# Layer-1 attention with queries made turned and kept in DRAM, their rotary halves exchanged by transfers

**Trace summary.** One profiled execution on the slowest core, in us unless ns is written; L12 is line 12 of the kernel. 1 busy time (PEld: TensorE's weight loads), 2 busy tenths in 40 slices (PEclk: granted clock), 3 DMA queues, 4 the chain that ended last, 5 costly groups with the idle time before them and its releaser, 6 DMA issues. The chain is left out here.

```text
span 1439.9 us, 25117 instructions
## 1 busy us (share of the span) xinstructions
PE 1354.4 (94%) x7894; PEld 1147.0 (80%) x7895; DVE 692.6 (48%) x1634; ACT 557.5 (39%) x1766; POOL 615.4 (43%) x527
## 2 busy tenths in 40 slices
PE   6999899999999999999976879999999999999996
PEld 6934477878787878788755869999999999999992
DVE  6362376666676767676745822222323232222227
ACT  3431266565656565656535421121212111121214
POOL 0020155454545444444526447070735353472443
PEclk9899999999999999999998989999999999999999
DMA  9025791000000000000006678182855455582548
GB/s 301 1 88 137 261 385 50 16 15 15 15 15 15 15 15 15 15 15 15 16 8 209 219 253 263 32 299 59 294 181 195 167 186 174 180 281 78 150 157 314
DMA packets 73663, 184.20 MB, mean 128 GB/s; under 512 B 6640, under 2 KB 15232, under 8 KB 73296
## 3 DMA queue, kind: packets, MB, share of 16 engines
q0 software_dynamic: 25056, 96.99, 20.1%
q1 hardware_dynamic: 42944, 76.38, 16.1%
q10 hardware_dynamic: 5616, 10.23, 2.0%
HBM read 127.74 MB, written 55.84 MB: 127 GB/s over the span
## 5 line engine op out<-in xcount | busy, mean ns | idle before, releaser
L1922 PE MATMUL bank<-expert_weights,rows_t 128*128 x1872 | 360.2, 348 | 4.2 <-DVE rows_t L1832 4.2
L1922 PEld LDWEIGHTS bank<-expert_weights,rows_t 128*128 128x128 f32 x1872 | 341.9, 190 | 8.1 <-issue 4.9
L1005 ACT ACTIVATE room<-bank,room 128x256 f32<-128x256 f32 (+1 forms) x512 | 209.3, 416 | 115.4 <-DVE room L918 115.4
L1033 POOL TENSOR_TENSOR room<-room 128x1024 f32<-128x1024 f32 (+1 forms) x128 | 187.9, 1468 | 119.6 <-DVE room L895 119.6
L1844 DVE TENSOR_TENSOR x_keep<-x_keep,bank 128x400 f32<-128x400 f32 x78 | 44.5, 571 | 304.1 <-ACT x_keep L1764 302.7
L769 PE MATMUL bank<-room 96*128 (+2 forms) x1024 | 188.9, 327 | 0.0
L1149 POOL TENSOR_TENSOR expert_weights<-x_keep,expert_weights 128x1600 fp32r<-128x1600 f32 (+2 forms) x49 | 159.9, 3265 | 52.2 <-DMA expert_weights<-w 51.6
L769 PEld LDWEIGHTS bank<-room 96*128 96x128 f32 x1024 | 159.1, 191 | 13.6
L1945 PE MATMUL bank<-expert_weights,act_t 128*128 x702 | 167.3, 392 | 1.9 <-ACT act_t L1769 1.0
L1044 POOL TENSOR_TENSOR room<-room 128x256 f32<-128x256 f32 x128 | 93.1, 727 | 171.1 <-DVE room L979 169.8
L1945 PEld LDWEIGHTS bank<-expert_weights,act_t 128*128 128x128 f32 x702 | 132.7, 189 | 27.2 <-issue 2.4
(11 more groups left out here) (260 smaller groups left out, 1814.9 us busy)
## 6 DMA issues: line engine op xcount, KB each, us to landing
expert_weights<-w POOLq DMA_DIRECT2D x31, 800.0 KB, 6.9
x_keep<-w POOLq DMA_DIRECT2D x28, 800.0 KB, 5.2
x_keep<-w POOLq DMA_DIRECT2D x14, 768.0 KB, 5.3
expert_weights<-w POOLq DMA_DIRECT2D x14, 768.0 KB, 7.0
rows_by_expert<-room SPq DMA_DIRECT2D x1, 9984.0 KB, 29.8
results_by_row<-room SPq DMA_DIRECT2D x1, 9984.0 KB, 55.4
x_keep<-rows_by_expert SPq DMA_DIRECT2D x39, 256.0 KB, 4.0
results_by_row<-x_keep ACTq DMA_DIRECT2D x39, 256.0 KB, 3.7
```

The lines of the kernel that those rows point to most:

```text
L1005: last = sc.activation(Pr[:, m % 4, hh, 0:w], scores_bank(m)[:, w * hh:w * hh + w], ACT.Exp, bias=nb[:, par, hh:hh + 1], accum_out=sm[:, p ...
L1033: g.tensor_tensor(pr, pr, rs[:, one[1] % 2].unsqueeze(2).broadcast_to([P, 4, w]), ALU.mult).then_inc(normed, 1)
L1922: last = mm(psum(2 * hf + w)[:, 0:HF], xgT[:, par, of_x, P * k:P * k + P], W[:, ds(off + (of_w * SLOT + (k * 2 + w) * FF + hf * HF), HF)], ...
```

**Starting point.**

- time, median of 3: 1442.58 us (1441.43 to 1445.02)
- the profiled execution: 1441.77 us, span 1439.9 us
- TensorE busy over the span: 1354.4 us (94%)
- VectorE, ScalarE, Pool busy: 692.6, 557.5, 615.4 us
- granted TensorE clock, mean: 0.979
- first query product of attention starts: 163.7 us
- last one starts: 701.6 us

**Computes.**

```python
q = _rmsnorm(x @ wq_a.T, q_a_ln_w) @ wq_b.T            # latent of 128, then 32 heads x (64 nope + 64 rope)
q_pe = _apply_rope(_deinterleave(q_pe), cos, sin)      # x * cos + rotate_half(x) * sin
k_pe = _apply_rope(_deinterleave(k_pe), cos, sin)      # one key rope part for all heads
scores = jnp.einsum('bqhd,bkhd->bhqk', q_full, k_full) * softmax_scale
attn = jax.nn.softmax(jnp.where(causal, scores, min), axis=-1)
out = jnp.einsum('bhqk,bkhd->bqhd', attn, v).reshape(B, S, H * VD) @ wo.T
x = x + out * g                                        # g: the gate of the first layer
```

**Change tried.** Queries are made for two entries at once (a pair, 512 tokens) with the weights as the stationary operand, so that the product is already turned (query value on the partitions, tokens in the columns). A unit is four heads for one pair: two pieces of rope values (heads' first and second halves on opposite 64 partitions) and one piece of latent values, three matmuls of 512 columns each. Eight units are a pair. VectorE multiplies a rope piece by cosine and by sine, SyncE's transfers exchange the two halves of the sine product, Pool adds it a step later, and SyncE stores the sum to a DRAM tensor; ScalarE copies the latent piece, which is stored too. Units 0 to 6 of the first pair are made in the first stage, beside the gates of tiles 8 to 14; unit 7 at the start of attention; the others during attention, one in every four steps of entries 0 to 5. Each step's queries are loaded from DRAM by SyncE three steps ahead into a ring of four. The blanking stores of two DRAM tensors move from SyncE's queue to ScalarE's. The latents of all tiles are split once into high and low parts in the first stage.

```diff
-PT_RING = 8
+PT_RING, QT_RING = 8, 4
...
+        s.queries = nc.dram_tensor("turned_queries", [NB // 2, 4, 8, KC, 4, P], F32, kind="Internal").ap()
...
@@ first_stage, TensorE, in the loop over the gate tiles t
+                if UNITS_FROM <= t < NT - 1:
+                    u = t - UNITS_FROM
+                    pe.wait_ge(kt_out, 4)
+                    for part in range(3):
+                        if u:
+                            pe.wait_ge(s.l_out if part == 2 else s.roped, u if part == 2 else 2 * u + part - 1)
+                        make_piece(pe, s, 0, u, part, psum(part))
...
+def make_piece(pe, s, pair, u, part, bank):
+
+    at = P * (2 * u + part) if part < 2 else H * ROPE + P * u
+    tokens = ds(pair * 4 * P, 4 * P)
+    for i, (of_w, of_q) in enumerate(PASSES):
+        last = s.nc.tensor.matmul(bank, s.Wq[:, of_w, at:at + P], (s.QAL if of_q else s.QAH)[:, tokens],
+                                  start=(i == 0), stop=(i == 2))
+    last.then_inc(s.made, 1)
+
+
+def take_rope(dve, s, unit, par, bank):
+    v = s.nc.vector
+    dve.wait_ge(s.made, unit * 3 + par + 1)
+    if not (isinstance(unit, int) and unit == 0):
+        dve.wait_ge(s.u_kept[par], unit * 64)
...
+    v.tensor_tensor(u, q, over_e(s.tables_t[:, 0]), ALU.mult)
+    v.tensor_tensor(w, q, over_e(s.tables_t[:, 1]), ALU.mult).then_inc(s.roped, 1)
+
+
+def swap_halves(sp, s, unit, par):
+    sp.wait_ge(s.roped, unit * 2 + par + 1)
+    for to, of in ((slice(0, P // 2), slice(P // 2, P)), (slice(P // 2, P), slice(0, P // 2))):
+        sp.dma_start(s.swap[to, par], s.w[of, par]).then_inc(s.swapped[par], 16)
+
+
+def add_turned(pool, s, unit, par):
+    pool.wait_ge(s.swapped[par], unit * 32 + 32)
+    s.nc.gpsimd.tensor_tensor(s.u[:, par], s.u[:, par], s.swap[:, par], ALU.add).then_inc(s.q_added, 1)
+
+
+def latent_piece_leaves(act, s, unit, bank):
+    act.wait_ge(s.made, unit * 3 + 3)
+    if not (isinstance(unit, int) and unit == 0):
+        act.wait_ge(s.l_kept, unit * 64)
+    s.nc.scalar.activation(s.lat, bank, ACT.Copy).then_inc(s.l_out, 1)
...
+def keep_rope_piece(sp, s, pair, u, par):
+    for half in range(2):
+        for hd in range(2):
+            at = 64 * half + 32 * hd
+            sp.dma_start(to_queries(s, pair, u, 32 * half, 2 * par + hd),
+                         s.u[at:at + 32, par].rearrange("p (t n) -> p t n", t=4)).then_inc(s.u_kept[par], 16)
+
+
+def keep_latent_piece(sp, s, pair, u):
+    for head in range(4):
+        sp.dma_start(to_queries(s, pair, u, ROPE, head),
+                     s.lat[32 * head:32 * head + 32].rearrange("p (t n) -> p t n", t=4)).then_inc(s.l_kept, 16)
...
@@ attention, TensorE's step
-            if chunk_here(b, m, live):
...
-                w.chunk(b, m, n)
+            if making(b) and m % 4 != 1:
+                w.piece(b, m, pair, e, first)
...
-        if chunk_turned(b, m, live):
-            w.turn_q(b, m, n)
...
+            unit, part = unit_of(b, m), (0, None, 1, 2)[m % 4]
+            if part == 0:
+                pe.wait_ge(s.l_out, unit)
+            elif part == 2:
+                pe.wait_ge(s.roped, unit * 2 + 2)
+            elif m in (6, 14) and not (first and m == 6):
+                pe.wait_ge(proj_used, b * 2 + (0 if m == 6 else 1))
+            else:
+                pe.wait_ge(s.roped, unit * 2 + 1)
+            make_piece(pe, s, pair + 1, 4 * e + m // 4, part, psum(6))
...
@@ attention, VectorE's, ScalarE's, Pool's step
-            if chunk_here(b, m, live):
-                rope(dve, b, m, n)
+            if making(b) and m % 2 == 0:
+                take_rope(dve, s, unit_of(b, m), m // 2 % 2, psum(6))
...
-                if hh == 2 and chunk_turned(b, m, live):
-                    q_leaves(act, m, n)
...
+            if making(b) and m % 4 == 3:
+                latent_piece_leaves(act, s, unit_of(b, m), psum(6))
...
-        if chunk_here(b, m, live):
-            q_sum(pool, m, n)
+        if live and making(b) and m % 2 == 1:
+            add_turned(pool, s, unit_of(b, m), m // 2 % 2)
...
+    def sp_step(sp, b, m, pair, e, first=False, live=True):
+
+        if not (last_entry(b) and m + 3 >= 16):
+            ahead = m + 3
+            if ahead < 16:
+                bring_queries(sp, b, ahead, pair, e, b * 16 + m)
+            else:
+                bring_queries(sp, b + 1, ahead - 16, pair + e, 1 - e, b * 16 + m)
+        if making(b) and m % 2 == 0:
+            swap_halves(sp, s, unit_of(b, m), m // 2 % 2)
+        if making(b) and m % 4 == 2:
+            sp.wait_ge(s.q_added, unit_of(b, m) * 2 + 1)
+            keep_rope_piece(sp, s, pair + 1, 4 * e + m // 4, 0)
+        if m % 4 == 0 and (making(b) if m else making(b - 1)):
+            to, u = (pair + 1, 4 * e + m // 4 - 1) if m else (pair + e, 3 if e else 7)
+            sp.wait_ge(s.q_added, unit_of(b, m) * 2)
+            keep_rope_piece(sp, s, to, u, 1)
+            sp.wait_ge(s.l_out, unit_of(b, m))
+            keep_latent_piece(sp, s, to, u)
...
```

More of the change, by code:

```diff
@@ L159, in build @@
         s.messages_stored = [s.sem(f"messages_stored{i}") for i in range(4)]
+        s.queries = nc.dram_tensor("turned_queries", [NB // 2, 4, 8, KC, 4, P], F32, kind="Internal").ap()
+        s.made, s.roped, s.l_out, s.q_added, s.l_kept = (s.sem(n) for n in (
+            "pieces_made", "rope_taken", "latent_piece_out", "q_added", "latent_piece_kept"))
+        s.swapped = [s.sem(f"halves_swapped{i}") for i in range(2)]
+        s.u_kept = [s.sem(f"rope_piece_kept{i}") for i in range(2)]
         with ExitStack() as scope:
@@ L342, in _ @@
                     bring_wo(2 * i + 3)
-                keep_gate(2 * i)
-                keep_gate(2 * i + 1)
+                for t in (2 * i, 2 * i + 1):
+                    keep_gate(t)
+                    if t > UNITS_FROM:
+                        u = t - UNITS_FROM - 1
+                        for par in range(2):
+                            sp.wait_ge(s.q_added, 2 * u + par + 1)
+                            keep_rope_piece(sp, s, 0, u, par)
+                        sp.wait_ge(s.l_out, u + 1)
+                        keep_latent_piece(sp, s, 0, u)
+                    if UNITS_FROM <= t < NT - 1:
+                        swap_halves(sp, s, t - UNITS_FROM, 0)
+                        swap_halves(sp, s, t - UNITS_FROM, 1)
         @block.gpsimd
@@ L378, in _ @@
             g.tensor_tensor(lat, lat, kvln.unsqueeze(1).broadcast_to([P, NT, KVR]), ALU.mult).then_inc(k_ready, 1)
+            for u in range(7):
+                for par in range(2):
+                    add_turned(pool, s, u, par)
         @block.scalar
@@ L541, in _ @@
                     fold_rest(t // 2 - 1)
+                if t == 4:
+                    for g in range(4):
+                        dve.wait_ge(qat_out, g + 1)
+                        v.tensor_tensor(s.QAL[:, 4 * P * g:4 * P * g + 4 * P], psum(g),
+                                        s.QAH[:, 4 * P * g:4 * P * g + 4 * P], ALU.subtract).then_inc(qal_out, 1)
                 if t == 8:
@@ L544, in _ @@
                         dve.wait_ge(lat_turned, 4 + g + 1)
-                        v.tensor_scalar(s.KT[0:KC, 512 * g:512 * g + 512], psum(g)[0:KC], SCALE, None, ALU.mult)
+                        v.tensor_scalar(s.KT[0:KC, 512 * g:512 * g + 512], psum(g)[0:KC], SCALE, None,
+                                        ALU.mult).then_inc(kt_out, 1)
+                    dve.wait_ge(tables_in, 16)
+                if UNITS_FROM <= t < NT - 1:
+                    for par in range(2):
+                        take_rope(dve, s, t - UNITS_FROM, par, psum(par))
             fold_rest(NB - 1)
@@ L649, in _, with query_slots @@
                         last.then_inc(lat_turned, 1)
+                if UNITS_FROM <= t < NT - 1:
+                    u = t - UNITS_FROM
[4 more added lines that the diff above has]
+                        make_piece(pe, s, 0, u, part, psum(part))
+def query_slots(s):
+    s.u, s.w, s.swap = (s.carve(2, 4 * P) for _ in range(3))
+    s.lat = s.carve(4 * P)
@@ L716, in pt_slot, with making, unit_of @@
         return m % 8 if m < 8 else (m % 4) * 2 + kt
-    def heads(m):
-        u = m % 8
-        return [4 * (4 * (u // 4) + ii) + u % 4 for ii in range(4)]
+    def making(b):
+        return not (isinstance(b, int) and b >= NB - 2)
+    def unit_of(b, m):
+        return b * 4 + (8 + m // 4)
     class PE:
@@ L725, in __init__, with piece @@
             self.pe = pe
-        def chunk(self, b, m, n):
+        def piece(self, b, m, pair, e, first):
             pe = self.pe
[L729 to L750, removed]
+            unit, part = unit_of(b, m), (0, None, 1, 2)[m % 4]
[8 more added lines that the diff above has]
+            make_piece(pe, s, pair + 1, 4 * e + m // 4, part, psum(6))
         def score(self, b, m, n):
             pe = self.pe
-            qt, u = m // 8, m % 8
             if not (isinstance(n, int) and n < 2):
@@ L766, in score @@
```

(131 more changed lines are left out.)

152 lines of the change are left out of this document (64 added, 88 removed).

**Outcome.** The kernel now needs 5.0% more time.

The changed kernel takes 1514.81 us (median of 4, 1511.69 to 1516.60) against 1442.01 us before: a ratio of 1.0499, 95% interval 1.0475 to 1.0523. The profiled execution spans 1514.7 us against 1439.9 us, 74.8 us more.

A forecast was written before the change was run, and what follows sets the result against it. TensorE was taken to set the pace in the steady part of layer-1 attention. From 1442.6 us, minus 84 gained, plus 25 for the VectorE and ScalarE chain and 8 for the blanking stores, came 1392 us, range 1364 to 1432.

The forecast's parts named there:

- Making seven units of queries in the first stage: First stage, where TensorE is busy for all of 36 us before attention: seven moved units cost 15 us and some waits.
- the dropped prologue of eight chunks: Prologue: its about 20 us go away and cancel the cost of the seven units moved into the first stage.
- The blanking stores share the engines with the new transfers: Start of attention: new transfers share the engines with blanking stores of up to 55.4 us, which adds 8 us.
- Entries 0 to 5 gain 0.59 us of TensorE a step: Attention: query product and transposes, 1.14 us a step, give way to matmuls of 0.55; about 57 us over 96 steps.
- the chain of maximum, exponentials and reciprocal: Attention steps on VectorE and ScalarE: wide steps come close to this chain, so 25 us of gain is lost, an estimate.
- Entries 6 and 7 make no queries and gain 27 us: Last attention entries: 24 of their steps lose the whole 1.14 us of query work, 27 us.
- The transfers take 7 of about 16 us of SyncE in four steps: SyncE in attention: 20 new issues every four steps at 0.35 us each take 7 of about 16 us.
- The way to be slower: SyncE's in-order waits: late exchanges cost 0.7 us in 128 steps, first-stage units unpaid; about 1460 us, chance of slower 0.13.
- the gain of 84 us: Attention on TensorE: 57 us from entries 0 to 5 and 27 us from entries 6 and 7, before deductions.

**Why the prediction was wrong.**

The prediction was 1392 us, faster by 50, and the kernel took 1515, slower by 73. The main cause is that work which had been off the critical path was put onto it in two places, which together cost 105 us: the first stage with its way into attention grew by 55.5 us (first score at 235.0 instead of 179.5 us), and the way from there to the first tile of the output projection grew by 50.0 us (99.7 instead of 49.7), while the rest of attention gained 30.3 us. Point by point:

- *Making seven units of queries in the first stage costs 15 us and some waits, and the dropped prologue of eight chunks pays for them.* This step failed most. TensorE's products were priced; the ring of transfers around them stood as "some waits" without a price. The ring is: cosine product, exchange, add, stores, landing, and only then the next cosine product, with all transfers in one SyncE queue that serves its waits in order. A tile of the gates, beside which one unit is made, went from 4.8 to 13.5 us. Loading the output weights from ScalarE's queue, so that no fold holds the stores, brought the first score 16.7 us earlier; a second set of buffers, taken by every second unit, brought it 14.1 us earlier by itself; both, with the blanking spread as well, 19.9 us. So these two links are shown. What then stayed is 35.6 us over the kernel before, and its cause is not shown: in the trace SyncE's queue issues for 8.9 of 10.2 us of a tile there, but no run took those issues away. TensorE's granted clock was also 0.80 in the changed kernel from 126.6 to 221.3 us, where the kernel before had 1.00 from 126.6 to 160.2 us; what that adds was not separated. The prologue paid 5.6 us and not 20: from the last gate tile to the first score it is 13.7 us instead of 19.3, as TensorE idles for 11.95 us until the first stage's last stores are issued, and then makes the one unit left over in 4.0 us.
- *The blanking stores share the engines with the new transfers, 8 us.* The stretch in which they do so, from the first score to the first projected tile, grew by 50.0 us, and half of the mechanism was missed: the diff puts these two large stores into ScalarE's stream, and the issue of the second holds ScalarE for 25.64 us when the first exponential is due. With the blanking spread over the steps in small stores the stretch fell by 42.2 us, so this cause is shown. With the two large stores kept, but the stores and exchanges of the units made during attention left out, it fell by 26.8 us. The DMA page of the Trainium skill ("DMA: Bandwidth & Descriptors", section "Issuing engines are not separate DMA queues") says that the issue takes sequencer time which is usually small beside the transfer. Here it was 25.64 us of 70.1, and on an engine that had no time to spare.
- *Entries 0 to 5 gain 0.59 us of TensorE a step, 57 us, less 25 us for the chain of maximum, exponentials and reciprocal on VectorE and ScalarE.* Over the ten half entries (eight steps each) from the first projected tile to the eleventh the gain was 357.6 - 350.4 = 7.2 us. The saving itself came nearly as forecast: counted from start to start over 64 steps, the old product and its transposes took 1.10 us a step (forecast 1.14) and the new matmuls take 0.60 (forecast 0.55). It is partly luck that both came so near, as only the first of the two prices was scaled down for overlapping records. So 3.9 us left TensorE in each half entry, and 0.36 of it arrived (35.74 to 35.38 us). The rest went in two ways: TensorE idles for 3.18 us a half where it was 1.04, and its other matmuls take 27.4 us a half where they took 25.9, at a granted clock of 0.98 where it was 1.00. The forecast had named another wait: of the 280 us from 380 us on TensorE waited 11.7 for VectorE to empty the PSUM bank that the query products share with the projection (3.9 in the kernel before), and 2.1 for the exponentials. With the stores and exchanges of these units left out half an entry fell to 33.95 us, and TensorE still idled for 2.46 us of it. A bank of its own for the new products was not tried.
- *Entries 6 and 7 make no queries and gain 27 us.* This held: from the eleventh projected tile to the last 167.7 us became 144.6, 23.1 us less.
- *The transfers take 7 of about 16 us of SyncE in four steps.* This was near: the issues of the exchanges, stores and query loads take 8.4 of 17.7 us between 402.1 and 685.1 us.
- *The way to be slower: a late exchange holds back the next query load by 0.7 us a step, and the first-stage units go unpaid, 1460 us.* The second half of it came true. The first is not what made the kernel slower: TensorE waited for queries for 2.1 us in the 240 us from 400 us on. It shows when SyncE is given one more store a step: then that wait is 12.2 us and half an entry takes 39.1 us. The sum does not fit its words either: 0.7 us in 128 steps is 90 us, so without a gain it gives more than 1530 us, and about 1460 only if the gain of 84 us stays in the sum.

**What to carry to other kernels.**

When a change moves work into another stage, price the whole ring there: every link up to the one that frees the buffer, and the order in which one queue serves the waits of unrelated transfers. When it moves a transfer to another engine's queue, ask what that engine has to do in the next microseconds; an issue is an instruction of that engine and can hold it. Price a matmul by the distance from its start to the next: the records of 143 new matmuls add up to 61.7 us, but from start to start 144 of them take 38.7. And a saving on TensorE is worth only what the waits beside it let through: here 3.9 us a half entry were saved and 0.36 arrived.

**What was not expected of the hardware.**

The second of two stores of 9984 KB, issued right behind the first, held its issuing engine for 25.64 us on ScalarE and for 21.25 us on SyncE, while the first took 0.48 and 0.43 us. The issue time is not ordered by size: in the changed kernel the median is 0.37 us for a store of 256 KB, 0.35 for a load of 192 KB, 0.44 for a store of 64 KB and 0.59 for an exchange of 128 KB. With TensorE waiting in the first stage its granted clock fell to 0.72 from 144 to 180 us; from 168 to 177 us it was 0.50, the lower of its two levels (1.2 GHz). The first product of a unit in there took 0.76 us where 0.47 us was seen at full clock.
